# A GpSimd clear of 256 columns in front of every indirect gather of a DLRM tower

**Trace summary.** One profiled execution on the slowest core, in us unless ns is written; L12 is line 12 of the kernel. 1 busy time (PEld: TensorE's weight loads), 2 busy tenths in 40 slices (PEclk: granted clock), 3 DMA queues, 4 the chain that ended last, 5 costly groups with the idle time before them and its releaser, 6 DMA issues.

```text
span 488.8 us, 8338 instructions
## 1 busy us (share of the span) xinstructions
PE 390.9 (80%) x3508; PEld 321.5 (66%) x3508; DVE 226.7 (46%) x120; ACT 167.2 (34%) x304; POOL 248.9 (51%) x264
## 2 busy tenths in 40 slices
PE   0758676696989869896889959899789959877996
PEld 0757454575868658775768648677567748676884
DVE  3979617191635627272445708173455705141110
ACT  1355115141254315431072404542054313432432
POOL 5547546466545656367354645365464664464002
PEclk9989977699999989898798979899799978897999
DMA  8656521255114341245023441153223441152121
GB/s 202 216 166 183 167 86 46 63 143 153 35 45 145 76 135 49 72 126 152 23 56 118 102 129 34 43 162 120 67 54 115 103 135 28 41 158 66 49 59 17
DMA packets 33661, 48.09 MB, mean 98 GB/s; under 512 B 21564, under 2 KB 24001, under 8 KB 32600
## 3 DMA queue, kind: packets, MB, share of 16 engines
q1 hardware_dynamic: 24782, 30.63, 21.0%
q0 software_dynamic: 8320, 16.86, 13.1%
q10 hardware_dynamic: 522, 0.07, 0.1%
HBM read 38.67 MB, written 8.86 MB: 97 GB/s over the span
## 4 chain that ended last, share of the span: by engine, by line
PE 66%; issue 17%; DVE 7%; another core or an unknown queue 4%; ACT 3%; DMA 2%; ACTq 1%; SPq 0%; DVEq 0%
PE turn_ps L417 22%; PE gram_ps L453 19%; PE mlp_ps L487 8%; PE turn_ps L409 7%; DVE onehot L669 7%; PE mlp_ps L500 6%; PE mlp_ps L471 2%; DMA work<-tbl 2%; PE mlp_ps L508 2%; ACT feat L583 1%; ACT parts L641 1%; ACT feat L563 1%; ACTq L276 0%; DVE parts L703 0%
## 5 line engine op out<-in xcount | busy, mean ns | idle before, releaser
L380 POOL DMA_INDIRECT rows<-tbl,idx x256 | 246.1, 961 | 202.0 <-PE turn_ps L417 75.6
L417 PE MATMUL turn_ps<-onehot,parts 125*128 125x512 f32 (+1 forms) x720 | 169.7, 392 | 24.9 <-issue 15.4
L669 DVE TENSOR_TENSOR onehot<-ids,rows_at 125x4096 fp32r<-125x4096 int32 (+1 forms) x40 | 164.8, 4150 | 37.4 <-PE turn_ps L417 18.5
L417 PEld LDWEIGHTS turn_ps<-onehot,parts 125*128 125x128 f32 x720 | 130.9, 204 | 55.2 <-issue 27.3
L453 PE MATMUL gram_ps<-feat 128*54 128x54 f32 x2048 | 91.8, 249 | 50.5 <-issue 43.3
L697 DVE COPY gram<-gram_ps 128x432 f32<-128x432 f32 x64 | 38.9, 608 | 196.4 <-remote 128.4
L453 PEld LDWEIGHTS gram_ps<-feat 128*54 128x54 f32 x2048 | 80.3, 163 | 64.7 <-issue 54.7
L563 ACT ACTIVATE feat<-turn_ps 128x512 f32<-128x512 f32 (+2 forms) x80 | 75.9, 991 | 69.8 <-PE turn_ps L409 54.9
L583 ACT ACTIVATE feat<-turn_ps 128x128 f32<-128x128 f32 x80 | 26.0, 434 | 119.2 <-remote 46.7
L409 PE MATMUL turn_ps<-const,rows 128*128 128x128 f32 x272 | 45.6, 293 | 17.4 <-DMA rows<-tbl,idx 13.0
L409 PEld LDWEIGHTS turn_ps<-const,rows 128*128 128x128 f32 x272 | 34.0, 149 | 27.8 <-issue 22.4
(11 more groups left out here) (18 smaller groups left out, 67.9 us busy)
## 6 DMA issues: line engine op xcount, KB each, us to landing
ids<-idx_cols SPq DMA_DIRECT2D x8, 1024.0 KB
scratch<-gram SPq DMA_DIRECT2D x28, 182.2 KB
work<-tbl SPq DMA_DIRECT2D x10, 448.0 KB
rows<-tbl,idx POOLq DMA_INDIRECT x256
scratch<-gram SPq DMA_DIRECT2D x28, 87.8 KB
pairs<-scratch SPq DMA_DIRECT2D x84, 29.2 KB
ids<-idx_cols SPq DMA_DIRECT2D x8, 256.0 KB
rows<-bottom SPq DMA_DIRECT2D x16, 64.0 KB
```

What stands on the lines that cost most here:

```text
L380: pool.indirect_dma_start(rows[t][:, j, :], None, tables[TABLE_AT[j - 1]], bass.IndirectOffsetOnAxis(ap=idx[t][:, j - 1:j], axis=0)).then_ ...
L417: pe.matmul(bank, parts[:, x, m, c, :], moving[:, c, :], start=(c == 0 and m == 0), stop=(c == VC - 1 and m == SPLIT - 1)))
L669: dve.tensor_tensor(onehot_of, ids_of.rearrange("p (o n) -> p o n", o=1).to_broadcast((VP, VC, n)), rows_at[0:VP, :].rearrange("p (c o) -> ...
```

**Starting point.**

| what | value |
|---|---|
| median of 3 | 492.93 us (489.09 to 496.89) |
| the profiled execution's own time | 490.59 us |
| its span | 488.8 us |
| TensorE matmuls busy | 390.9 us (80%) |
| VectorE busy | 226.7 us (46%) |
| ScalarE busy | 167.2 us (34%) |
| GpSimd busy | 248.9 us (51%), 246.1 us of it in the 256 gathers |
| mean granted TensorE clock | 0.906 |

**Computes.**

```python
e = jnp.stack([tbl_0[ids[:, 0]], ..., tbl_25[ids[:, 25]]], axis=1)
all_emb = jnp.concatenate([bottom_output[:, None, :], e], axis=1)
gram = jnp.einsum('bfd,bgd->bfg', all_emb, all_emb)
z = gram[:, _TRIU_I, _TRIU_J]
h = jnp.concatenate([z, bottom_output], axis=1)
h = jnp.maximum(h @ W_top1 + b_top1, 0.0)
h = jnp.maximum(h @ W_top2 + b_top2, 0.0)
y = h @ W_top3
```

**Patch.** A new buffer `spacer` of 128 x 256 float32 is cleared by GpSimd before each gather, after the wait for TensorE's signal. The clear raises a new semaphore `spaced`, and each clear first waits until the clears before it have finished. Nothing reads the buffer. The gathers, their order and their waits for the signals stay as they are.

```diff
+SPACE = 256
...
+        spacer = sb("spacer", [P, SPACE])
...
+        spaced = sem("spaced")
...
                         wait(pool, step_done, signals_ahead(b, t, j))
+                        wait(pool, spaced, TB * (X0 - 1) * b + (X0 - 1) * t + j - 1)
+                        pool.memset(spacer[:, :], 0.0).then_inc(spaced, 1)
                         pool.indirect_dma_start(
                             rows[t][:, j, :], None, tables[TABLE_AT[j - 1]],
                             bass.IndirectOffsetOnAxis(ap=idx[t][:, j - 1:j], axis=0)).then_inc(gathered[t][k], 16)
```

**Predicted.** TensorE and its partners were taken to set the pace in the repeating blocks, with GpSimd behind. 492.93 us plus 0.9 (about 0.4 at the start, 0.5 allowed for VectorE) gave about 493.8 us, range 490.0 to 499.0.

**After the run.** Change in run time: +1.0%.

The changed kernel took 494.46 us (median of 26 runs, 491.76 to 499.54), the kernel before 490.81 us in the same measurements (26 runs, 485.32 to 496.89). The ratio is 1.0104 with a 95% interval of 1.008 to 1.0128: about 5.1 us slower (0.0104 x 490.81). A ratio here compares only the fast runs, those within 1.5% of the fastest run of the same kernel, and so differs from the quotient of the medians (494.46 and 490.81 us, 3.65 us apart).

What follows compares the result with a forecast made beforehand.

Steps and rivals of the forecast that it cites:

- GpSimd's lateness is off the path: Repeating blocks: second tile's gathers end near 225 us, read from 236.72 us; 6.4 us of delay against over 20 us slack.
- The price of a clear: GpSimd's queue: 0.3 to 0.5 us per 256-column clear, 0.35 to 0.55 with dispatch; gathers from 1.25 to about 1.65 us apart.
- The way to 540 us: Repeating blocks: a clear costs 0.8 us, a gather 2.05, GpSimd sets the pace; slower by over 2% given chance 0.09.
- The start: First turn: three clears hold it back about 1.2 us; about 0.4 us is left, which the next wait may swallow.
- VectorE beside the clears: Where VectorE works beside the clears it could lose a little; 0.5 us allowed in all.

**Why the prediction was right or wrong.**

**The forecast time of 493.8 us against 494.46 us: inside the range, and "within 2%" came true.** The change itself was undersized. Forecast was +0.9 us on 492.93 us; measured is a ratio of 1.0104 (1.008 to 1.0128), about +5.1 us on the 490.81 us that 26 runs of the kernel before gave. By the medians of those 26 runs each it is 3.65 us, still four times the forecast. That the totals agree to 0.7 us is in part luck: the starting value, from three runs, lay 2.1 us high. What was right is why the kernel stays within 2%: GpSimd had idle time for the clears (busy 248.9 us before, 333.8 us after), and nobody but the first turn waits for rows.

**The step that failed: that GpSimd's lateness is off the path because gathers are issued long before they are read.** The slack was there: in the changed kernel too TensorE waited for gathered rows once only, for 13.9 us at the start (13.0 before). But rows that arrive in time are not all that a gather does. While gathers run, TensorE's short gram products (54 columns each) come a few at a time, and ScalarE acts late on TensorE's signals. With the gathers of blocks 1 to 7 left out, the kernel took 391.87 instead of 494.51 us, with each half of a first tile's gram products in those blocks at 1.81 us instead of 1.8 to 10 us. With the gathers left out and every clear kept it took 392.21 us. So the prediction put at nothing what it costs to have gathers run at other moments. It also had the delay too large: 6.4 us for the last of a tile's sixteen gathers, where 16 x 0.19 us make 3 us.

**The main cause: gathers hold up TensorE and ScalarE although nobody waits for their rows (about 100 us in this kernel), and the clears move the gathers.** By themselves 256 clears cost 0.3 us (392.21 - 391.87), no more than two runs of one kernel differ by, so the 1% appears only where clears and gathers are together. It depends on where the clears stand. In front of the last tile's sixteen gathers alone they gave 1.0116 (1.0056 to 1.0177), as much as all 256; in front of the 128 gathers of the second tiles 1.0123 (1.0038 to 1.0209); in front of the 128 gathers of the first tiles 0.9998 (0.9948 to 1.0048), no loss that is seen. One way in which a later gather can hold up the rest shows in the last block: in all eight traces with gathers ScalarE's copy of the last pick comes 2.5 to 3.0 us after the last gather starts, and the gram step waits for the copy; without gathers the copy comes 0.2 us after the dense layer's start. There the picks are half as wide, 15.4 to 20.5 us from the first pick to the dense layer, and sixteen gathers need 16 x 1.44 = 23 us, so that the burst outlasts the picks.

**What is not shown, and stays open.** That this delay in the last block is the loss. Counted from the block's first pick, the last gather starts 0.8 us later with clears in the last tile than without (21.1 against 20.3 us), and the kernel ends 1.6 us later (64.4 against 62.9 us), in ranges that overlap, of some 5 us. In the kernel with clears for the last sixteen gathers alone, 3.5 of the 5.8 us by which its trace is longer lie ahead of those clears. The repeating blocks may lose too: with clears everywhere except in the last tile, twelve runs had a median of 500.99 us against 493.54 us, and a ratio of 1.0034 (0.997 to 1.0098) that neither shows nor excludes a loss. Nor is it shown that the delay alone does it. Clears of one partition, which delay gathers almost as much (1.41 us from gather to gather), gave 1.0023 (0.9968 to 1.0078); this leaves room for the bytes of a clear to add something while gathers run. Which part of a gather does the harm, its preparation on GpSimd or its transfer, was not tried.

**The price of a clear: right by itself, oversized in the queue.** Forecast was 0.3 to 0.5 us, with dispatch 0.35 to 0.55 us. A clear took 0.327 us, but with it gathers moved only from 1.25 to 1.44 us apart, 0.19 us net. The way to 540 us, with GpSimd as the pace, was thus far off: 32 gathers at 1.44 us are 46 us of a block of 56.

**The start: the delay was right, its price was not.** The first turn on TensorE moved from 12.96 to 13.94 us, near the 1.2 us forecast, yet the first pick began at 14.67 us instead of 14.84 us: it had been waiting for VectorE's `parts`, whose first piece VectorE began at 11.58 instead of 13.48 us in that run.

**VectorE beside the clears: no loss.** Its comparisons took 4149 ns on average, against 4150 before. The Trainium skill, page "SBUF — State Buffer", section "Who interferes with whom", has it that a VectorE instruction with at most one SBUF input outside the two-port modes doesn't contend with GpSimd; the comparison reads one operand from SBUF and one from PSUM, and the trace agrees. The same section of the Trainium skill states that TensorE and ScalarE never wait on anyone for SBUF ports; with clears and no gathers the trace agrees (392.21 against 391.87 us), and the holes and late copies beside gathers show that TensorE and ScalarE are held up in some other way.

**What to carry to other kernels.**

An engine that nobody waits for is not free if what it issues disturbs others: leave its transfers out in one run, and see what the time does, before calling it off the path. Here that one run showed about 100 us where the waits on the rows of these gathers showed none (the wait of 13 us at the start is there in both kernels). When transfers are paced against another engine's work, compare the length of the burst with that of the stretch it should fit into, for the shortened last block too; whether a burst that ends before the short products begin saves time was not tried here. And before a difference between two traces is put down to a change, look at a stretch in which the two kernels are the same: here one such stretch took 303.8 us in one trace and 308.9 us in the other, a difference as large as the whole loss.

**What the runs showed of the hardware.**

- 224 indirect gathers of 128 rows cost about 100 us of a 494.5 us kernel (0.45 us each) with TensorE waiting for no row of theirs. In the gram step 64 records of products took 1.81 us with no gather about and up to 10 us while gathers ran, in groups whose starts lie about 0.71 us apart or twice that.
- Wide picks hardly suffer: in the changed kernel, with a burst of gathers from 208 us on, the five picks from 206.39 to 227.5 us (sixteen products of 512 columns each) took 3.96 to 3.99 us, as without gathers. The holes within a row of products were seen in the gram step, whose products have 54 columns.
- A signal from TensorE to ScalarE can come 8 us late while a burst of gathers runs (the pick done by 448.3 us, its copy at 456.69 us); in all eight traces with gathers that copy starts 2.5 to 3.0 us after the last gather's start. Without gathers it starts 0.2 us after the dense layer that follows the pick.
- The holes cost a second time through the clock. These are windows of 2 us in the changed kernel (us; busy time and count of PE, PEld, DVE, ACT and POOL; granted clock; DMA share; GB/s):

```profile
230.00:232.00 2.00, 1.00 (x31) 1.00 (x32) 0.00 (x0) 0.06 (x1) 1.75 (x3) 1.00 0.60 227
236.00:238.00 2.00, 0.93 (x8) 0.52 (x8) 0.00 (x0) 0.00 (x0) 1.84 (x3) 0.50 0.23 66
240.00:242.00 2.00, 2.00 (x26) 1.67 (x28) 0.61 (x1) 0.92 (x1) 1.27 (x2) 0.50 0.04 8
244.00:246.00 2.00, 2.00 (x10) 1.77 (x11) 2.00 (x2) 0.00 (x0) 1.23 (x2) 1.00 0.00 0
```

The granted clock is full (2.4 GHz) as the holes begin, half (1.2 GHz) in them and for some microseconds after TensorE is busy again, so that the next 64 gram products took 2.95 instead of 1.81 us.
- The trace doesn't say what holds the instructions up. The Trainium skill, page "NOTIFIC — the notification-queue block", section "7.1 Overflow: three behaviours, one of which stalls the engine", states that the block which writes the profiler's records pushes back on its producers inside rather than lose a record; whether the holes come from there no run here shows, as every run timed here has a recorded span and clock.
